# Squares of the MLP and the second branch summed by accumulating DMAs, rotations on VectorE

### What is the reference?

```python
h = _layernorm(x) * (1 + ca) + sa
x = x + ga * rglru(h)      # W_in, gates, complex scan a*h + x, W_out
h = _layernorm(x) * (1 + cb) + sb
x = x + gb * ffn(h)
# ffn:
gate, up = jnp.split(jnp.einsum('bsd,hd->bsh', x, wq_gu), 2, axis=-1)   # 2048 hidden
h = _silu(gate) * up
hn = h * rsqrt(mean(h * h) + eps)
return jnp.einsum('bsh,dh->bsd', hn, wq_p)
```

### What does the change do?

- `add_squares` on GpSimd was one addition in each slot. Now ScalarE writes squares to four buffers `sqr`, and GpSimd issues one accumulating DMA of 512 KB for each two slots, which adds them to the two halves of `ssum`; a one-element addition (`tick`) stands ahead of each. `ssq` on TensorE sums both halves and stands after the projection in slot 0.
- The x1 of a chunk is stored to `out` as soon as it is made, and the second branch is added in DRAM by accumulating DMAs; `keep_x1` on ScalarE and the additions of `finish` on GpSimd are gone.
- The four products with the sine and `input_i` move from GpSimd to VectorE.
- On VectorE some work stands in other slots.

```diff
-        x1c = sb("x1c", [P, NT, D], f32)
+        sqr = sb("sqr", [P, 4, TOK], f32)
...
@@ sync
-                    sp.wait_ge(sg["x1_kept"], NT * (i + 1))
-                    sp.wait_ge(sg["z2_ready"], NT * (i + 1))
-                    load_x1(i + 1)
+                if a2:
+                    for b in range(B):
+                        sp.wait_ge(sg["x1_ready"], NT * (i + 1) + JB * (b + 1))
+                        sp.dma_start(rows(out, i + 1, b), x1n[:, b * JB:(b + 1) * JB, :])\
+                          .then_inc(sg["x1_stored"], 16)
...
@@ tensor
                     for j in range(NT):
-                        last = mm(PX[0][:, j:j + 1], ssum[:, j * P:(j + 1) * P], ones[:, :], start=True, stop=True)
+                        for n in range(2):
+                            last = mm(PX[0][:, j:j + 1], ssum[:, n, j * P:(j + 1) * P], ones[:, :],
+                                      start=n == 0, stop=n == 1)
                     last.then_inc(sg["ssq_done"], 1)
...
                     if f:
                         gate_up(hm, 1)
-                    if prev and hm == 0:
-                        ssq()
...
                     if hm < 2 and prev:
                         proj(c - 1, HM - 2 + hm, False)
+                    if prev and hm == 0:
+                        ssq()
...
@@ scalar, hidden
+                    if hm >= 6 and hm % 2 == 0:
+                        act.wait_ge(sg["sum_done"], SUMS * c + 16 * (hm // 2 - 2))
+                    A(sqr[:, hm % 4, :] if hm > 1 else ssum[:, hm, :], hb[:, hm % 2, :], ACT.Square)\
+                        .then_inc(sg["hid_sq"], 1)
...
-                    if f and 5 <= hm < 5 + NT:
-                        keep_x1(hm - 5)
-                    if a2 and hm == 9:
+                    if a2 and hm == 10:
                         split_state(0)
                         split_state(1)
...
@@ vector
+                def input_i():
+                    V.tensor_tensor(xi, xi, ra[:, :, :], ALU.mult).then_inc(sg["vi_ready"], 1)
...
                     if which:
+                        V.tensor_tensor(by_seg(rg), phase, by_seg(xr), ALU.mult).then_inc(sg["ui_sin"], 1)
                         V.tensor_tensor(ra[:, :, :], rb[:, :, :], xi, ALU.mult).then_inc(sg["ui_cos"], 1)
                     else:
                         V.tensor_tensor(rd[:, :, :], rb[:, :, :], xr, ALU.mult).then_inc(sg["ur_cos"], 1)
+                        V.tensor_tensor(by_seg(rf), phase, by_seg(xi), ALU.mult).then_inc(sg["ur_sin"], 1)
...
+                    if prev and hm == 1:
+                        rms_factor()
                     if a2:
+                        if hm == 1:
+                            root_gain()
                         if hm == 4:
-                            root_gain()
                             gain()
                         if hm == 5:
+                            input_i()
                             rotate_in(0)
-                    if a1 and hm == 5:
+                        if hm == 6:
+                            add_in(0)
+                            rotate_in(1)
+                        if hm == 7:
+                            scan(0)
+                            add_in(1)
+                        if hm == 8:
+                            scan(1)
+                        if hm == 9:
+                            rotate_out(0)
+                            rotate_out(1)
+                        if hm == 10:
+                            add_out()
+                    if a1 and hm == 10:
                         dve.wait_ge(sg["x_in"], 16 * B * (b + 1))
                         norm_stats(0, z, b, "ln1")
-                    if a2:
-                        if hm == 5:
-                            rotate_in(1)
-                        if hm == 6:
-                            add_in(0)
-                            scan(0)
-                        if hm == 7:
-                            add_in(1)
-                            scan(1)
-                        if hm == 8:
-                            rotate_out()
-                        if hm == 9:
-                            add_out()
-                        if hm == 10:
-                            split_state(0)
-                            split_state(1)
-                    if a1 and hm == 10:
+                    if a2 and hm == 11:
+                        split_state(0)
+                        split_state(1)
+                    if a1 and hm == 11:
                         norm_rstd(0, b, "ln1")
-                    if a1 and hm == 11:
                         norm_polish(0, b, "ln1")
                         norm_apply(0, z, "z1_ready")
-                    if prev and hm == 0:
-                        rms_factor()
...
@@ gpsimd
                     pool.wait_ge(sg["hid_sq"], HM * c + hm + 1)
-                    if hm > 1:
-                        pool.wait_ge(sg["sum_done"], SUMS * c + hm - 1)
-                    G.tensor_tensor(ssum[:, :], ssum[:, :], sq[:, :], ALU.add).then_inc(sg["sum_done"], 1)
+                    if hm > 3:
+                        pool.wait_ge(sg["sum_done"], SUMS * c + 16 * (hm // 2 - 1))
+                    if hm > 3 or prev:
+                        pool.wait_ge(sg["ticked"], (HM // 2 - 1) * c + hm // 2 - 1)
+                    G.tensor_tensor(tick[:, :], tick[:, :], tick[:, :], ALU.add).then_inc(sg["ticked"], 1)
+                    G.dma_start(ssum, sqr[:, hm % 4 - 1:hm % 4 + 1, :], accum_op=ALU.add).then_inc(sg["sum_done"], 16)
...
+                def finish(b):
+                    pool.wait_ge(sg["y_free"], NT * (c - 1) + JB * (b + 1))
+                    if b == 0:
+                        pool.wait_ge(sg["x1_stored"], 16 * B * c)
+                    G.dma_start(rows(out, i - 1, b), (yb, ev)[b][:, :, :], accum_op=ALU.add)\
+                     .then_inc(sg["out_added"], 16)
...
-                    if hm and f:
+                    if f and hm > 1 and hm % 2:
                         add_squares(hm)
```

More of the change, by code:

```diff
@@ L99, in adaln_block @@
         hid = sb("hid", [P, 3, TOK], f32)
-        s, sq, ssum = (hid[:, n, :] for n in range(3))
+        s, ssum = hid[:, 0, :], hid[:, 1:3, :]
         hb = sb("hb", [P, 2, TOK], f32)
@@ L105, in adaln_block @@
         mhalf = sb("mhalf", [P, NT], f32)
+        tick = sb("tick", [P, 1], f32)
         st6 = sb("st6", [P, 2, NT, 6], f32)
@@ L108, in adaln_block @@
         nw = sb("nw", [P, 3, 4, NT], f32)
-        raw = x1c
+        raw = sqr
         as_bf16 = lambda t: t[:, :, :].rearrange("p a t -> p (a t)").bitcast(bf16)
@@ L139, in adaln_block @@
         sg = {n: sem(n) for n in (
-            "x_in", "x_again", "out_stored", "cond_in", "consts_in", "wmod_in0", "wmod_in1", "win_in", "wout_in", "wg_in",
+            "x_in", "x_again", "cond_in", "consts_in", "wmod_in0", "wmod_in1", "win_in", "wout_in", "wg_in",
             "raw_in0", "raw_in1", "raw_in2", "raw_in3",
@@ L158, in adaln_block @@
             "gate_done", "silu_done", "up_done", "hid_ready", "hid_hi", "hid_sq", "hid_lo", "sum_done",
-            "proj_done", "ssq_done", "rms", "y_free", "out_ready", "x1_kept",
+            "proj_done", "ticked", "ssq_done", "rms", "y_free", "out_added", "x1_stored",
             "ln1_root", "ln2_root", "rms_root")}
-        SUMS = HM - 1
+        SUMS = 16 * (HM // 2 - 1)
         LN, RMS = NT + 11, 5
+        Z2 = 16 * B // NT
         block = ctx.enter_context(nc.Block())
@@ L287, in iteration @@
                     load_z(i + 2)
-                if prev:
+                if a2:
                     for b in range(B):
[L290 to L293, removed]
-                    sp.wait_ge(sg["x1_kept"], NT * (i + 1))
-                    sp.wait_ge(sg["z2_ready"], NT * (i + 1))
-                    load_x1(i + 1)
+                        sp.wait_ge(sg["x1_ready"], NT * (i + 1) + JB * (b + 1))
+                        sp.dma_start(rows(out, i + 1, b), x1n[:, b * JB:(b + 1) * JB, :])\
+                          .then_inc(sg["x1_stored"], 16)
+                if a2 and a1:
+                    done = 16 * B * (i + 2)
+                    sp.wait_ge(sg["x1_stored"], done)
+                    sp.wait_ge(sg["z2_ready"], done)
+                    load_x1(i + 2)
             iterations(sp, iteration)
-            sp.wait_ge(sg["out_stored"], 16 * B * CHUNKS)
+            sp.wait_ge(sg["x1_stored"], 16 * B * CHUNKS)
+            sp.wait_ge(sg["out_added"], 16 * B * CHUNKS)
         @block.tensor
@@ L419, in t2 @@
                     if k == 0:
-                        pe.wait_ge(sg["z2_ready"], NT * (a + 1))
+                        pe.wait_ge(sg["z2_ready"], 16 * B * (a + 1))
                     if k >= 2:
@@ L587, in e1 @@
                             if prev:
-                                act.wait_ge(sg["out_ready"], NT * c)
+                                act.wait_ge(sg["out_added"], 16 * B * c)
                             if i_is(i, -1):
@@ L677, in e5_hi @@
```

(55 more changed lines are left out.)

### Where does the old version spend its time?

The page is one execution under the profiler, slowest core; times in us unless marked ns, Lnnn a source line. Parts: engine busy times, 40 slices in busy tenths (PEclk is TensorE's granted clock), DMA queues, the critical chain, the costliest instruction groups (busy, mean ns, idle before and its releaser), DMA issues.

```text
span 2196.4 us, 27269 instructions
## 1 busy us (share of the span) xinstructions
PE 1960.0 (89%) x9058; PEld 1074.3 (49%) x9058; DVE 1709.6 (78%) x2368; ACT 1145.3 (52%) x1818; POOL 898.6 (41%) x520
## 2 busy tenths in 40 slices
PE   5551799999999999999999999999999999999998
PEld 4431345545454545555454545545454545545554
DVE  6869796987869596978869595978869595978832
ACT  5574645546363645546363645546363745446342
POOL 3334243443525262534435262534425162534432
PEclk9665899999999999999999999999999999999999
DMA  6421000101010010101000010001010010000000
GB/s 214 129 62 38 20 15 5 39 20 38 19 38 19 19 38 0 38 19 38 19 38 19 19 38 10 28 19 38 19 38 19 19 38 19 19 19 20 20 20 19
DMA packets 47207, 71.93 MB, mean 33 GB/s; under 512 B 6209, under 2 KB 14401, under 8 KB 47170
## 3 DMA queue, kind: packets, MB, share of 16 engines
q1 hardware_dynamic: 47170, 71.46, 9.5%
HBM read 54.67 MB, written 16.78 MB: 33 GB/s over the span
## 4 chain that ended last, share of the span: by engine, by line
PE 44%; DVE 26%; issue 14%; ACT 11%; POOL 3%; SPq 0%; DVEq 0%; ACTq 0%; DMA 0%; POOLq 0%
PE PG L444 10%; PE PU L444 10%; PE Y L454 9%; PE PX L386 8%; PE PX L309 6%; DVE rfg L1023 3%; DVE hb L1073 3%; ACT ev L575 3%; DVE hr L1078 3%; DVE ra L1011 2%; ACT hid L702 2%; DVE ph L959 2%; DVE z L926 2%; DVE h L941 1%; ACT hid L689 1%
## 5 line engine op out<-in xcount | busy, mean ns | idle before, releaser
L1214 POOL TENSOR_TENSOR hid<-hid 128x512 f32<-128x512 f32 x240 | 388.4, 1618 | 721.6 <-ACT hid L702 721.6
L444 PE MATMUL PU<-h,wgu 128*128 128x512 f16 x2048 | 505.4, 391 | 77.0 <-DVE hb L1073 77.0
L454 PE MATMUL Y<-wpr,hr 128*128 128x512 f32 x2048 | 570.8, 421 | 0.0
L444 PE MATMUL PG<-h,wgu 128*128 128x512 f16 x2048 | 491.9, 381 | 4.6 <-DVE h L941 2.5
L696 ACT ACTIVATE hr<-hb 128x512 fp32r<-128x512 f32 x256 | 161.1, 629 | 558.3 <-DVE hb L1073 558.0
L454 PEld LDWEIGHTS Y<-wpr,hr 128*128 128x128 f32 x2048 | 389.8, 191 | 106.0 <-issue 4.1
L444 PEld LDWEIGHTS PU<-h,wgu 128*128 128x128 bf16 x2048 | 198.4, 100 | 342.1 <-DVE hb L1073 113.2
L444 PEld LDWEIGHTS PG<-h,wgu 128*128 128x128 bf16 x2048 | 179.8, 98 | 261.7 <-issue 53.5
L1073 DVE SCALAR_TENSOR_TENSOR hb<-PU,hid 128x512 f32<-128x512 f32 x256 | 175.0, 684 | 150.2 <-PE PU L444 141.8
L689 ACT ACTIVATE hid<-PG 128x512 f32<-128x512 f32 x256 | 150.6, 588 | 241.7 <-PE PG L444 241.5
L1078 DVE TENSOR_TENSOR hr<-hb,hr 128x512 fp32r<-128x512 f32 x256 | 219.4, 857 | 71.5 <-ACT hr L696 71.5
(11 more groups left out here) (162 smaller groups left out, 2665.8 us busy)
## 6 DMA issues: line engine op xcount, KB each, us to landing
z<-in_L_attn_x_dram SPq DMA_DIRECT2D x32, 512.0 KB, 4.0
x1n<-in_L_attn_x_dram SPq DMA_DIRECT2D x32, 512.0 KB, 3.7
out_dram<-x1c SPq DMA_DIRECT2D x32, 512.0 KB, 2.8
x1c<-in_L_ffn_w_gate_up_dram SPq DMA_DIRECT2D x32, 256.0 KB, 3.7
x1c<-in_L_ffn_w_proj_dram SPq DMA_DIRECT2D x16, 256.0 KB, 3.4
x1n<-in_L_wmod_dram SPq DMA_DIRECT2D x3, 1024.0 KB, 5.2
xri<-in_L_wmod_dram SPq DMA_DIRECT2D x3, 1024.0 KB, 5.8
rfg<-in_L_attn_W_in_dram SPq DMA_DIRECT2D x1, 1024.0 KB, 8.4
```

The lines of the kernel that those rows point to most:

```text
L444: last = mm(bank[:, :], wgu[:, k, up * H + hm * P:up * H + (hm + 1) * P], h2[:, p, k, :], start=k == p == 0, stop=k == KD - 1 and p == 1)
L454: last = mm(Y[j][:, :], hr[:, hm % 4, p, j * P:(j + 1) * P], wpr[:, hm, :], start=hm == p == 0, stop=hm == HM - 1 and p == 1)
L1214: G.tensor_tensor(ssum[:, :], ssum[:, :], sq[:, :], ALU.add).then_inc(sg["sum_done"], 1)
```

### How long did it take before?

| what | before |
|---|---|
| time, median of 3 (lowest to highest) | 2200.17 us (2197.8 to 2201.04) |
| the profiled execution: time, span | 2198.32 us, 2196.4 us |
| TensorE busy | 1960.0 us, 89% |
| VectorE busy | 1709.6 us, 78% |
| ScalarE busy | 1145.3 us, 52% |
| GpSimd busy | 898.6 us, 41% |
| `ssq` on TensorE (line 466), one chunk | 0.95 us |
| a load of 512 KB into `z`, issue to landing | 4.0 us |

### Faster or slower?

Change in run time: +1.4%.

The kernel after took 2230.36 us (median, 2229.57 to 2232.28), the kernel before 2198.99 us: a ratio of 1.0142, with a 95% interval of 1.0129 to 1.0155. Both are medians of four executions; the 2200.17 us shown ahead is the median of the first three of them. So the change costs 31 us: less than 2%, but clear of the noise.

The account below looks back on a forecast made before the run. TensorE was taken to bound the kernel, waiting mostly for VectorE's `hb`. Gains of 105 us against losses of 145 us gave 40 us slower, taken as 30 because slack hides some: 2230 us, range 2165 to 2290.

Parts of the forecast that it names:

- TensorE's waits for `hb` and `yb` go, 79 us: Steady part: VectorE's products run faster with GpSimd quiet, slots 1 to 9 fit, and about 79 us of TensorE waits go.
- The slow matmuls behind before's longest wait go, 26 us: Matmuls behind the longest idle time, 3.33 instead of 1.90 us and 0.45 more next, go: about 26 us over 14 chunks.
- VectorE is 2.6 us late at slot 11, so TensorE waits 5.6 us, 84 us in all: Lateness from slots 9 and 10, 0.6 us for `hidden` and 2.4 for two splits idle TensorE 5.6 us, 15 times.
- The 7.2: VectorE's slot 10, with the statistics (four of 674 ns), was to hold 7.2 us against a slot of 5.33.
- The lower clock behind it, 28 us: Behind TensorE's idle time at slot 11, slow matmuls were to cost 1.9 us each time, 28 us in all.
- The doubled `ssq`: The doubled sums of squares on TensorE were to cost 0.9 us a chunk, 13 us in all.
- `ssq` waits for the accumulating DMA, 20 us: Last DMA starts after slot 15's square and lands 4 to 6 us later; `ssq` waits 1 to 2 us, about 20 us.
- The opposite case of the forecast: VectorE not late at slot 11, clock stays up, 3 us idle without slow stretch: near 2160 us; chance of faster 0.27.

### Why was the prediction right, and where its terms were off?

The main cause of the slowdown: on VectorE the split of the state into its high and low part stands behind `hidden` (the product of gate and up) of slot 11, while TensorE's first products with W_out, `w_out(0)`, which need the low part, still follow the up product of that slot at once. TensorE waits 4.5 us in each chunk (61.5 us from 400 us on), and the matmuls behind the wait run partly at the lower clock (31 us more busy time). Two runs show it. With the split back in slot 10 and the statistics of z (the input of a later chunk) in slot 4, and all else of the change kept, the kernel took 2146.7 us instead of 2230.4, and both the wait and the slow matmuls were gone but for 12.5 and 2 us. With the kernel before and the split alone put into slot 11, it took 2261.4 us instead of 2199.5; there nearly all of the 62 us is waiting, as TensorE's busy time stayed at 1959 us. With the split alone back in slot 10 it took 2186.8 us, since the statistics then held up the next product.

Point by point, in the order of the forecast:

- *TensorE's waits for `hb` and `yb` go, 79 us.* Right: neither is among the waits of after from 400 us on. The reason held too: a 128x1024 product took 2597 ns before and 1215 ns after, with GpSimd quiet, and with the squares added on GpSimd again three products took 2290 ns. The page "SBUF — State Buffer" of the Trainium skill says in "Who interferes with whom" that a VectorE instruction with two SBUF inputs contends with a GpSimd instruction that reads SBUF; these numbers agree.
- *The slow matmuls behind before's longest wait go, 26 us.* Right: behind the wait of 2.58 us the up product and the projection took 1.6 to 1.9 us more than usual in each of 14 chunks, 26 us in all, and after has no such place. The group of the up product fell by only 12.4 us (505.4 to 493.0) because it is slow behind `ssq` now.
- *VectorE is 2.6 us late at slot 11, so TensorE waits 5.6 us, 84 us in all.* The mechanism was right, the term too large: 4.5 us a chunk, with 1.5 us of lateness. Slots 9 and 10 held 5.75 and 6.19 us instead of 6.0 and 7.2. The 7.2 leave room for a copy of the carry at its time before, 1084 ns; after it took 171 ns. The rest is that an operation in a row costs 1.13 us from start to start, not 1.2. With the statistics moved out of slot 10 the wait was 3.2 us: that much is the place of the split, and 1.3 us the lateness.
- *The lower clock behind it, 28 us.* About right: `w_out` was busy 31.1 us more (175.3 to 206.4), and 29.4 us of it went with the wait in the run at 2146.7 us (177.0). In one chunk the granted clock was 0.50, which is 1.2 GHz, from 1203 to 1209 us, right behind the wait, and 24 matmuls took 8.26 instead of 5.35 us. The page "TensorE: Matmul & The Clock Gate" of the Trainium skill says in "Part 1" that the clock depends on how busy the array has been lately; the runs agree as far as they go, since the long products stood behind waits, though not every wait had them behind it.
- *The doubled `ssq` (the sums of the squares over the columns, on TensorE), 13 us.* 1.94 us instead of 0.95 in most chunks, 15 us; over the span the group grew by 19.5 us, from 15.3 to 34.8, as some took longer, most of all two behind longer waits (3.19 us behind 2.38 us of waiting, and at the end of the kernel 3.58 us behind 2.97, at a granted clock of 0.50).
- *`ssq` waits for the accumulating DMA, 20 us.* Right: 20.0 us. The DMA of 512 KB took 4.5 us from issue to landing, inside the 4 to 6 us of the forecast. The page "DMA: Bandwidth & Descriptors" of the Trainium skill gives in "Anatomy of one DMA" a fit of 2.0 us and 1 us for each 436 KB, an estimate of 3.2 us here; 4.5 us was measured, and that decides.
- *Not in the forecast:* behind `ssq`'s wait and its one-column matmuls gate and up products took 2.84 and 2.67 us instead of 1.90 and 1.89, at a granted clock of 0.66. In 13 of the 15 places from 400 us on the products behind `ssq` were 1.2 to 2.1 us longer, 21.5 us in all. With `ssq` moved one slot on, where it did not wait, the two groups fell from 505.0 and 493.0 to 491.0 and 485.1 us.
- *Not in the forecast either:* a wait costs TensorE a little more than its idle time. Before, with no wait, the up product started 1.74 us behind the gate product (1155.84 and 1157.58); with 0.61 us of waiting between them (1161.17 and 1163.68) it was 2.51 us, 0.16 us more than the two together, as products in a row overlap in the timeline and these did not. Before had 82 waits for `hb` and `yb`, after has 29 longer ones in their place; 53 fewer give an estimate of 8.5 us. And the preparation was shorter: the first `w_out` of the steady part started at 453.8 instead of 460.6 us; why stays open.

```profile
1157.58 1.89 PE L444 MATMUL PU<-h,wgu 128*128 128x512 f16 x8
...
1163.68 1.90 PE L444 MATMUL PU<-h,wgu 128*128 128x512 f16 x8 [0.61 <-DVE hb L1073]
```

The forecast's sum was 40 us of loss, and it took off 10 us for slack, for which it had no row. The measured terms give 79.5 + 26 + 8.5 + 7 = 121 us of gain and 61.5 + 31 + 18 (the `ssq` from 400 us on) + 20 + 21.5 = 152 us of loss, so 31 us, where the spans differ by 34.2. That the forecast's 30 us is so near is in part luck: the wait at slot 11 was put 22 us too high, the 21.5 us behind `ssq` were missing, and the 10 us taken off stood in for the overlap and the shorter preparation. The opposite case of the forecast, an idle time of 3 us with no low clock, came half true when the statistics were moved: 3.2 us, the clock still fell, and 2203.9 us.

### What carries over to other kernels?

When work is moved to a later slot of one engine's program, look for the first reader on the other engines and where it stands in theirs: here two placements on VectorE cost 84 us, and all the rest of the change, with 161 us less of VectorE's busy time, was worth 53 us. Take the load of a slot per engine against the slot's length; what exceeds it is carried to the next slot and lands on the first product that is waited for. A wait of TensorE has to be priced with the matmuls behind it, which may run at the lower clock, and over all chunks and not one: here the same place cost 1.3 us in one chunk and 3.0 in another. A fix that only shifts the wait to the next product (44 us instead of 84) keeps part of that price.

### What did the runs show of the hardware?

- Scans of 128x256 on VectorE, 930 and 972 ns while GpSimd worked, took 730 ns with GpSimd quiet, though only the rotations had been taken to be slowed.
- An accumulating DMA of 512 KB from SBUF to SBUF took 4.5 us from issue to landing, and GpSimd was occupied 0.88 us with each issue. Into DRAM the same size took 5.7 and 7.5 us.
- The same wait was followed by slow matmuls in some chunks and not in others. With the split alone back in slot 10, a wait of 1.9 us stood ahead of 24 matmuls that took 7.04 us in 8 chunks and 5.35 us in 5; in the kernel before with the split in slot 11, a wait of 3.2 us was followed by longer matmuls in 9 of 14 chunks. Behind waits of 0.9 us ahead of `w_out` none was slow.
- A wait between two products of TensorE cost 0.16 us on top of its idle time (2.51 us from start to start with 0.61 us of waiting, 1.74 us without).
- 16 one-column matmuls behind a wait of 1.12 us were followed by long products; with no wait right ahead of them the next product took 2.11 us, no longer than usual. Which of wait and small matmuls weighs more was not taken apart: no run had the wait without them.
